# Three stages of an eight-stage transformer kernel put in another order

## The chip, the cores and the metric

One core of one Trainium2 chip runs the whole program. The metric is device time in microseconds (us) from launch to end. TensorE (PE) multiplies matrices into the eight banks of PSUM, VectorE (DVE), ScalarE (ACT) and GpSimd (POOL) work on data in SBUF, and SyncE (SP) issues the DMAs. Each engine runs its own instructions in the order in which they are written; between engines only semaphores order the work. Nothing is scheduled by a tool: the order is that of the code.

## The reference

Four layers, each an attention-like step and a feed-forward step, on 1024 tokens of width 256 (`x`: 4 x 256 x 256). The change touches three of the eight steps.

```python
x = x + _L0_xattn_ref(...)
x = x + _L0_ffn_ref(_layernorm(x), ...)      # l1: changed
x = x + _L1_xattn_ref(...)
x = x + _L1_ffn_ref(...)
x = x + _L2_xattn_ref(_layernorm(x), ctx, ctx, ...)   # l4: changed
x = x + _L2_ffn_ref(...)
x = x + _L3_xattn_ref(_layernorm(x), ctx)    # l6: changed
x = x + _L3_ffn_ref(...)
```

- l1 is a mixture of eight experts. A gate gives each token two experts and two weights (softmax, the two largest, softmax again); every expert is computed for every token, `gelu(x W1 + b1) W2 + b2`, and added with its weight, which is zero for the others.
- l4 is an mLSTM attention of 16 heads. The weight of key t for query s is `exp(log_D - max)` for t up to s and nothing after, times the product q·k; the sums over t are divided by a normalizer, each head is brought to mean 0 and variance 1 and scaled.
- l6 rounds `x` and `ctx` to fp8 values, `x` with one scale per token and 128 columns, multiplies the two and adds the product with its scales.

## The kernel before

Each step is a function (`l0` to `l7`) with one block of code per engine, and every engine meets at the end of a block before the next begins. Tokens lie in eight tiles of 128 (`t`); "two passes" below means that TensorE runs an f32 matmul as two rows of the trace.

**l1.** `ln_pe` turns the normalized tokens. Then TensorE runs the gate (L754), `up(0)` (L763), the transposes of the gate's weights (L782), the products with the bias b2 in the place of a zeroth expert (`down` with `combT`), and then for each expert e `up(e+1)` and `down(e)` (L774). `up` writes banks 3 and 4 and waits for the gelu that empties them; `down` writes banks 5, 6, 0, 1 in turn and waits for the VectorE additions to `x` (L819, L824). Between the gate and the transposes stands a chain of small instructions on VectorE (L797 to L810) with two exponentials on ScalarE. ScalarE's order is: exponentials, copies of the transposed weights (L838), then all gelus (L845).

**l4.** The loop runs over eight units i (a batch and eight of its heads). For a unit TensorE makes four *maxima* (`maxima(n)`, L1756, n = 4·unit + 0..3): each spreads two heads' negated maxima over a bank, 4 or 5 by turns, and waits until the exponentials two groups before have left that bank. ScalarE turns group n into exponentials (L1944, L1946) in one of nine pieces of memory; GpSimd cuts off the future (`causal`, L1674); VectorE multiplies with the products q·k (`weigh`, L1852), which TensorE made into banks 0 to 3 (`products`, L1731). `products(u, 0)` and `products(u, 1)` fill the four banks, `products(u, 2)` reuses them when `weigh(u, 1)` is done, and `products(u+1, 0)` when `weigh(u, 2)` is. `values` (L1770) sums over keys, ScalarE keeps the sums (`keep_sums`, L1955), `turn_sums` (L1779) turns them, and from the fourth unit on VectorE normalizes the unit of three before (`normalize`, L1861 to L1865) between `weigh(i, 2)` and `weigh(i+1, 0)`. The exponentials of unit u ≥ 3 wait for `values(u-3, 1)`, whose memory they take.

**l6.** TensorE turns the eight tiles of the quantized ctx (L2280), ScalarE copies them out (L2299) and after that takes the square root of the variance (L225). VectorE normalizes (L217), takes the maxima per 128 columns (L2245), computes scales, quantizes in five wide steps of 2048 columns (L2204 to L2213), multiplies the small scales (L2257), and then adds the products into `x` tile by tile (L2264) with the statistics for the next step (L2268). TensorE turns the quantized x and multiplies (L2288) into banks 4 and 5 by turns.

Of the kernel before, what the change touches and what calls it, by code (L numbers as in the profile page):

```python
# [12 lines left out]
ALU = mybir.AluOpType  # L13
# [7 lines left out]
P = 128  # L21
# [705 lines left out]
def l1(k):  # L727
# [12 lines left out]
    down_banks = (5, 6, 0, 1)  # L740

    with nc.Block() as block:
# [6 lines left out]
        def _(pe):  # L749
            wait_weights(pe, k, "l1")  # L750
            ln_pe(k, s)
            for t in range(NT):
                for c in range(KC):
                    last = nc.tensor.matmul(bank[2][:, t * M_E:(t + 1) * M_E], k.xnT[:, c, t * P:(t + 1) * P],  # L754
                                            v["gate"][:, c, :], start=(c == 0), stop=(c == KC - 1))
            last.then_inc(gate_full, 1)
# [35 lines left out]
        @block.vector
        def _(dve):
# [18 lines left out]
            for u in range(4 * (M_E + 1)):  # L812
                e, j = divmod(u, 4)
# [4 lines left out]
                if e == 0:  # L818
# [10 lines left out]
        def _(act):  # L829
            ln_act(k, s)  # L830
            wait_weights(act, k, "l1")
            act.wait_ge(sub_ready, 1)
            nc.scalar.activation(prob, lg, ACT.Exp).then_inc(exp_ready, 1)
            act.wait_ge(sub2_ready, 1)
            nc.scalar.activation(lg, comb, ACT.Exp).then_inc(exp2_ready, 1)
            act.wait_ge(combT_full, 1)
# [3 lines left out]
            for g in range(2 * M_E):  # L840
                e, n = divmod(g, 2)
                act.wait_ge(up_full, g + 1)
                if e >= 2:
                    act.wait_ge(down_full, 4 * e)
                nc.scalar.activation(hT[:, e % 2, n * HALF:(n + 1) * HALF], bank[3 + g % 2][:], ACT.Gelu,  # L845
                                     bias=v["b1"][:, e:e + 1]).then_inc(gelu_done, 1)
# [764 lines left out]
def l4(k):  # L1611
# [38 lines left out]
    with nc.Block() as block:  # L1650
# [52 lines left out]
        def _(pe):  # L1703
# [78 lines left out]
            for n in range(4):  # L1782
                maxima(n)
            pe.wait_ge(v1_ready, 1)
            pe.wait_ge(emT_ready, 1)
            for i in range(UN):
# [7 lines left out]
                if i:  # L1794
                    values(i - 1, 0)
# [761 lines left out]
```

## Time and profile before

| | |
|---|---|
| three runs | 1776.11, 1778.11, 1778.55 us; median 1778.11 |
| the profiled execution | 1778.7 us, of which 1776.7 us is the span from the first to the last instruction |
| busy in the span | PE 88%, DVE 65%, ACT 53%, POOL 33% |
| l1 (from the end of the block before to its own) | 113 to 193 us |
| l4 | 981 to 1101 us |
| l6 | 1330.6 to 1369.1 us |
| l7, the last | 1369.4 to 1771.5 us; the rest is the store |

PEclk in a row is the granted TensorE clock as a share of 2.4 GHz. In a row of the timeline "x16" says that sixteen trace rows are merged, and the bracket gives how long the engine had been idle and whose event ended it. A busy PE is not PE at its peak, since ends of matmuls are modelled.

### The profile page before, as it was taken

The numbers are of one execution on the slowest core, as the hardware profiler recorded it, in microseconds if no ns is written. First come the engines' busy times: TensorE is split into PE (matmuls) and PEld (weight loads), VectorE is DVE, ScalarE is ACT, GpSimd is POOL, SyncE is SP. The second block draws the span as 40 slices with busy tenths as digits, with TensorE's granted clock in tenths as the row PEclk, the third lists the DMA queues.
The fourth block names the chain that finished last, engine by engine and source line by source line (L and its number), as shares of the span: only waits on it lengthen the run. The fifth ranks groups of instructions, "written<-read, shape, count | busy, mean of one in ns | idle before, by whom it ended". The sixth has DMA issues, their size and how long they took to land. (4 is left out here: it accounts for less than half of the span.)

```text
span 1776.7 us, 23946 instructions
## 1 busy us (share of the span) xinstructions
PE 1560.2 (88%) x8671; PEld 1194.7 (67%) x8671; DVE 1161.1 (65%) x2385; ACT 936.7 (53%) x1627; POOL 593.1 (33%) x400
## 2 busy tenths in 40 slices
PE   6869979999978889999998773999992999999998
PEld 3546546666654477777776452788881899999997
DVE  5764577676742289899987447445557766666665
ACT  4622345554553488888888552322212566555554
POOL 1000000000001144444444224354420666666664
PEclk9969999999988989899899786899995899999999
DMA  3040100000001000000000500000003111111000
GB/s 137 2 159 1 56 0 1 0 1 0 1 1 71 0 1 1 1 0 1 1 1 1 226 1 1 1 1 1 1 3 119 54 49 46 46 48 48 1 1 24
DMA packets 16548, 49.24 MB, mean 28 GB/s; under 512 B 3880, under 2 KB 4784, under 8 KB 14512
## 3 DMA queue, kind: packets, MB, share of 16 engines
q1 hardware_dynamic: 15280, 47.20, 7.6%
q8 instruction: 69, 1.13, 0.3%
q10 hardware_dynamic: 1152, 0.53, 0.1%
q14 instruction: 47, 0.39, 0.1%
HBM read 46.67 MB, written 1.05 MB: 27 GB/s over the span
## 5 line engine op out<-in xcount | busy, mean ns | idle before, releaser
L2441 DVE SCALAR_TENSOR_TENSOR x_sb<-bank,SC_late_sb,x_sb 128x256 f32<-128x256 f32 x512 | 206.3, 476 | 128.8 <-PE bank L2372 128.8
L2477 POOL TENSOR_TENSOR l_a_lo_sb<-SC_late_sb,l_a_hi_sb 128x512 fp32r<-128x512 f32 x136 | 177.8, 1309 | 63.7 <-ACT SC_late_sb L2462 63.7
L1496 POOL MEMSET ctx_sb<- 90x2048 f32 x1 | 1.8, 1802 | 517.1 <-POOLq L901 517.1
L2457 ACT ACTIVATE SC_late_sb<-bank 128x512 f32<-128x512 f32 x136 | 80.2, 590 | 143.2 <-PE bank L2358 143.2
L2372 PE MATMUL bank<-l_w_hi_sb,l_a_hi_sb 128*128 128x256 f32 x544 | 153.7, 282 | 1.3 <-DVE x_sb L2436 1.3
L2372 PE MATMUL bank<-l_w_hi_sb,l_a_lo_sb 128*128 128x256 f32 x544 | 153.9, 283 | 0.0
L2372 PE MATMUL bank<-l_w_lo_sb,l_a_hi_sb 128*128 128x256 f32 x544 | 153.9, 283 | 0.0
L1510 POOL TENSOR_TENSOR WB_sb<-l_keyexp_sb 128x1035 f32<-128x1035 f32 x32 | 61.6, 1945 | 242.9 <-DVE WB_sb L1451 94.7
L2468 POOL TENSOR_TENSOR l_w_lo_sb<-WA_late_sb,l_w_hi_sb 128x512 fp32r<-128x512 f32 x68 | 88.7, 1305 | 116.5 <-DVE l_w_hi_sb L2394 116.5
L1562 ACT ACTIVATE WA_sb<-bank,l_negm_sb 128x1024 f32<-128x1024 f32 (+1 forms) x96 | 102.6, 1104 | 21.9 <-PE bank L1332 21.8
L2358 PE MATMUL bank<-l_xT_hi_sb,l_w_hi_sb 128*128 128x512 f32 x272 | 107.4, 395 | 0.0
L2358 PE MATMUL bank<-l_xT_lo_sb,l_w_hi_sb 128*128 128x512 f32 x272 | 107.1, 394 | 0.0
L2372 PEld LDWEIGHTS bank<-l_w_hi_sb,l_a_hi_sb 128*128 128x128 f32 x544 | 104.2, 191 | 4.3 <-issue 1.7
L2358 PE MATMUL bank<-l_xT_hi_sb,l_w_lo_sb 128*128 128x512 f32 x272 | 106.3, 391 | 0.0
L2372 PEld LDWEIGHTS bank<-l_w_lo_sb,l_a_hi_sb 128*128 128x128 f32 x544 | 104.2, 191 | 2.6
L2372 PEld LDWEIGHTS bank<-l_w_hi_sb,l_a_lo_sb 128*128 128x128 f32 x544 | 104.2, 191 | 0.0
L2183 POOL TENSOR_TENSOR l_inter_lo_sb<-l_prod_sb,l_inter_hi_sb 128x512 fp32r<-128x512 f32 (+1 forms) x48 | 62.1, 1295 | 110.9 <-DVE l_prod_sb L2096 110.9
L2155 ACT ACTIVATE l_sg_sb<-bank 128x512 f32<-128x512 f32 (+1 forms) x48 | 28.7, 597 | 120.1 <-PE bank L2036 85.4
L2461 ACT ACTIVATE l_a_hi_sb<-SC_late_sb 128x512 fp32r<-128x512 f32 x136 | 86.1, 633 | 4.4
L1332 PE MATMUL bank<-grid_sb,simT_hi_sb 90*128 90x512 f32 x192 | 69.5, 444 | 19.7 <-ACT WA_sb L1562 19.6
L976 PE MATMUL bank<-WB_sb,SC_sb 128*128 128x512 f32 x128 | 67.2, 650 | 21.5 <-ACT WB_sb L1145 21.5
L2462 ACT ACTIVATE SC_late_sb<-SC_late_sb 128x512 f32<-128x512 f32 x136 | 83.5, 614 | 0.0
(400 smaller groups left out, 4198.6 us busy)
## 6 DMA issues: line engine op xcount, KB each, us to landing
WA_late_sb<-experts SPq DMA_DIRECT2D x68, 256.0 KB, 2.6
WB_sb<-l_gu SPq DMA_DIRECT2D x1, 5632.0 KB, 18.5
WB_sb<-l_dn SPq DMA_DIRECT2D x1, 3072.0 KB, 25.7
ctx_sb<-ctx SPq DMA_DIRECT2D x2, 1024.0 KB, 6.7
WB_sb<-l_w SPq DMA_DIRECT2D x2, 1024.0 KB
WA_sb<-l_wq SPq DMA_DIRECT2D x1, 2048.0 KB, 11.3
WA_sb<-l_wo SPq DMA_DIRECT2D x1, 2048.0 KB, 17.9
WB_sb<-l_up_e SPq DMA_DIRECT2D x1, 2048.0 KB, 9.4
```

The lines of the kernel that those rows point to most:

```text
L976: last = nc.tensor.matmul(bank[7][:], val[:, 2 * (t // 2) + tc, kv * P:(kv + 1) * P], pT[:, g % 2, tc, :], start=(tc == 0), stop=(tc == 1))
L1332: last = nc.tensor.matmul(bank[2 * (n % 2) + j][:], simT[part][0:KK, h * P:(h + 1) * P], grid[0:KK, c0:c0 + 512], start=(part == 0), stop= ...
L1562: nc.scalar.activation(p_of(g, h), scores_of(g, h), ACT.Exp, bias=negm[:, g // 2, h:h + 1]).then_inc(e_done, 1)
L2183: nc.gpsimd.tensor_tensor(lo, prod[0:m, q % 2, :], hi.bitcast(F32), ALU.subtract).then_inc(inter_ready, 1)
L2358: last = nc.tensor.matmul(bank[g % 4][:], wt[a][:, i % R_SPLIT, c * R_I:(c + 1) * R_I], xT[b][:, c, n * HALF:(n + 1) * HALF], start=(c == ...
L2372: last = nc.tensor.matmul(bank[4 + u % 4][:, m * D:(m + 1) * D], aT[a][:, i % R_AHEAD, t * P:(t + 1) * P], wt[b][:, i % R_SPLIT, D:2 * D], ...
L2441: last = nc.vector.scalar_tensor_tensor(k.x[:, t, :], src[:, m * D:(m + 1) * D], route[:, t, i - R_SHC:i - R_SHC + 1], k.x[:, t, :], ALU.m ...
L2457: nc.scalar.activation(r[:, g % 4, :], bank[g % 4][:], ACT.Relu).then_inc(relu_used, 1)
L2461: nc.scalar.activation(aT[0][:, i % R_AHEAD, n * HALF:(n + 1) * HALF], r[:, g % 4, :], ACT.Square)
L2462: nc.scalar.activation(sq[:, g % 4, :], r[:, g % 4, :], ACT.Square).then_inc(a_hi_ready, 1)
L2468: nc.gpsimd.tensor_tensor(wt[1][:, i % R_SPLIT, :], expert_raw(k, i), wt[0][:, i % R_SPLIT, :].bitcast(F32), ALU.subtract).then_inc(w_lo_r ...
L2477: nc.gpsimd.tensor_tensor(aT[1][:, i % R_AHEAD, ts], sq[:, g % 4, :], aT[0][:, i % R_AHEAD, ts].bitcast(F32), ALU.subtract).then_inc(a_lo_ ...
```

## The change

- l1: `up(0)` goes ahead of the gate, `up(1)` behind it. The order of the additions is now expert 0, expert 1, the bias, expert 2 and so on (`turns`); `up` runs two experts ahead of `down`, and the transposes of the gate's weights stand behind `down` of expert 0. ScalarE does the gelus of expert 0 ahead of the gate's exponentials and those of expert 1 between them and the copies.
- l4: six maxima stand ahead of the loop where four stood, and in iteration i TensorE makes groups 2 and 3 of unit i+1 and groups 0 and 1 of unit i+2.
- l6: the square root goes to the front of ScalarE, the normalizing and quantizing is done in two halves of four tiles, the multiplication with the scale moves to ScalarE (sixteen activations of 128 columns), TensorE turns and multiplies by halves, and the products take four banks.

```diff
 l1, TensorE
+    turns = [0, 1, BIAS, *range(2, M_E)]
...
             up(0)
-            pe.wait_ge(comb_ready, 1)
             for t in range(NT):
-                last = nc.tensor.transpose(bank[(7, 2)[t // 4]][0:M_E, ...], comb[:, t, :], k.ident[:])
-            last.then_inc(combT_full, 1)
-            pe.wait_ge(combT_ready, 2)
-            down(0, combT[0:M_E, :], v["b2"])
-            for e in range(M_E):
-                if e + 1 < M_E:
-                    up(e + 1)
+                for c in range(KC):
+                    last = nc.tensor.matmul(bank[2][:, t * M_E:(t + 1) * M_E], ...)
+            last.then_inc(gate_full, 1)
+            up(1)
+            for n, e in enumerate(turns):
+                if e == BIAS:
+                    pe.wait_ge(combT_ready, 2)
+                    down(4 * n, combT[0:M_E, :], v["b2"])
+                    continue
                 pe.wait_ge(gelu_done, 2 * e + 2)
-                down(4 * (e + 1), hT[:, e % 2, :], v["w2"][:, e, :])
+                down(4 * n, hT[:, e % 2, :], v["w2"][:, e, :])
+                if e == 0:
+                    pe.wait_ge(comb_ready, 1)
+                    for t in range(NT):
+                        last = nc.tensor.transpose(bank[(7, 2)[t // 4]][0:M_E, ...], comb[:, t, :], k.ident[:])
+                    last.then_inc(combT_full, 1)
+                if e + 2 < M_E:
+                    up(e + 2)
...
 l4, TensorE
-            for n in range(4):
+            for n in range(6):
                 maxima(n)
...
             for i in range(UN):
                 if i + 1 < UN:
-                    maxima(4 * (i + 1))
-                    maxima(4 * (i + 1) + 1)
+                    maxima(4 * (i + 1) + 2)
...
                 products(i, 2)
+                if i + 1 < UN:
+                    maxima(4 * (i + 1) + 3)
                 if i:
                     values(i - 1, 0)
+                if i + 2 < UN:
+                    maxima(4 * (i + 2))
                 if i + 1 < UN:
-                    maxima(4 * (i + 1) + 2)
                     products(i + 1, 0)
                     products(i + 1, 1)
+                if i + 2 < UN:
+                    maxima(4 * (i + 2) + 1)
                 if i:
                     values(i - 1, 1)
-                if i + 1 < UN:
-                    maxima(4 * (i + 1) + 3)
...
 l6, VectorE
+            def quantized(g):
+                c = cols_of(g)
+                dve.wait_ge(scaled_ready, g + 1)
+                for step in range(1, QUANTIZE_STEPS - 1):
+                    quantize(k, step, None, None, scaled[:, c], magic[:, c], None)
+                nc.vector.tensor_tensor(flat(xq_b)[:, c], scaled[:, c], magic[:, c], ALU.subtract).then_inc(xq_ready, 1)
...
+            normalized(0)
+            normalized(1)
+            for g in range(GROUPS):
+                quantized(g)
...
 l6, ScalarE
-            for u in range(2 * NT):
-                if u == NT:
-                    ln_act(k, s, transposed=False)
+            ln_act(k, s, transposed=False)
...
+            for g in range(GROUPS):
+                act.wait_ge(rx_ready, g + 1)
+                for b in range(GT * KC * g, GT * KC * (g + 1)):
+                    last = nc.scalar.activation(scaled[:, b * P:(b + 1) * P], flat(k.xn)[:, b * P:(b + 1) * P], ACT.Copy,
+                                                scale=rx[:, b:b + 1])
+                last.then_inc(scaled_ready, 1)
```

TensorE at the start of l1, before (WB_sb holds the weights; L754 is the gate, L763 `up`, L782 the transposes, L774 `down`):

```order
L754 MATMUL bank<-WB_sb,xnT_sb 128x8 x16
L763 MATMUL bank<-xnT_sb,WB_sb 128x512 x4
L782 MATMUL bank<-ident_sb,SC_sb 8x128 x8
L774 MATMUL bank<-WB_sb,SC_sb 128x256 x8
L763 MATMUL bank<-xnT_sb,WB_sb 128x512 x4
```

and now (L760 is `up`, L779 the gate, L771 `down`, L793 the transposes):

```order
L760 MATMUL bank<-xnT_sb,WB_sb 128x512 x4
L779 MATMUL bank<-WB_sb,xnT_sb 128x8 x16
L760 MATMUL bank<-xnT_sb,WB_sb 128x512 x4
L771 MATMUL bank<-WB_sb,SC_sb 128x256 x8
L793 MATMUL bank<-ident_sb,SC_sb 8x128 x8
```

Between the gate and the transposes that need its result there are now an `up` and a `down` where there was one `up`.

TensorE in iteration 1 of l4, before, from `products(1, 2)` on (L1770 is `values`, four L1756 rows are one group of maxima, the L1731 row of 128x256 is `products(2, 0)` and `products(2, 1)`):

```order
L1731 MATMUL bank<-xnT_sb,SC_l_sb 128x128 x8
L1770 MATMUL bank<-WA_sb,SC_l_sb 32x256 x4
L1770 MATMUL bank<-WA_sb,SC_l_sb 32x128 x4
L1756 MATMUL bank<-l_negM_hi_sb,l_picks_sb 128x256
L1756 MATMUL bank<-l_negM_lo_sb,l_picks_sb 128x256
L1756 MATMUL bank<-l_negM_hi_sb,l_picks_sb 128x256
L1756 MATMUL bank<-l_negM_lo_sb,l_picks_sb 128x256
L1731 MATMUL bank<-xnT_sb,SC_l_sb 128x256 x8
```

and now, from the same instruction on (L1745 products, L1770 maxima, L1784 values):

```order
L1745 MATMUL bank<-xnT_sb,SC_l_sb 128x128 x8
L1770 MATMUL bank<-l_negM_hi_sb,l_picks_sb 128x256
L1770 MATMUL bank<-l_negM_lo_sb,l_picks_sb 128x256
L1770 MATMUL bank<-l_negM_hi_sb,l_picks_sb 128x256
L1770 MATMUL bank<-l_negM_lo_sb,l_picks_sb 128x256
L1784 MATMUL bank<-WA_sb,SC_l_sb 32x256 x4
L1784 MATMUL bank<-WA_sb,SC_l_sb 32x128 x4
L1770 MATMUL bank<-l_negM_hi_sb,l_picks_sb 128x256
L1770 MATMUL bank<-l_negM_lo_sb,l_picks_sb 128x256
L1770 MATMUL bank<-l_negM_hi_sb,l_picks_sb 128x256
L1770 MATMUL bank<-l_negM_lo_sb,l_picks_sb 128x256
L1745 MATMUL bank<-xnT_sb,SC_l_sb 128x256 x8
```

Two groups of maxima stand between the two products where one stood; the groups are of later heads.

ScalarE in l6, before (L2299 copies turned tiles, L225 is the square root and its table):

```order
L2299 ACTIVATE SC_late_sb<-bank 128x2x128 [waits l0_rows_ready] x8
L225 ACT_TABLE_LOAD
L225 ACTIVATE ln_std_sb<-ln_var_sb 128x8 [waits l0_ln_var_ready]
L2299 ACTIVATE SC_late_sb<-bank 128x2x128 [waits l0_rows_ready] x8
```

and now (L2363 copies, L2372 multiplies by the scale; semaphores bear the name of their first user):

```order
L225 ACT_TABLE_LOAD
L225 ACTIVATE ln_std_sb<-ln_var_sb 128x8 [waits l0_ln_var_ready]
L2363 ACTIVATE SC_late_sb<-bank 128x2x128 [waits l0_rows_ready] x8
L2372 ACTIVATE SC_late_sb<-xn_sb,SC_late_sb 128x128 [waits l0_kproj_full]
L2372 ACTIVATE SC_late_sb<-xn_sb,SC_late_sb 128x128 x7
```

The table and the square root have passed the eight copies, and the scaling stands between the two sets of copies.

## Rows read from the trace of the kernel before

**Rows 1.** Busy time in two stretches: start:end, length, engines, clock, DMA

```profile
120.00:131.00 11.00, 10.94 (x37) 8.67 (x38) 2.04 (x15) 1.54 (x3) 0.00 (x0) 0.50 1.00 422
980.00:1101.00 121.00, 76.28 (x756) 53.05 (x756) 66.28 (x117) 57.53 (x157) 37.10 (x39) 0.77 0.20 83
```

**Rows 2.** Timeline of l1 on TensorE: start, duration, engine, line, form, idle before

```profile
120.06 6.99 PE L754 MATMUL bank<-WB_sb,xnT_sb 128*128 128x8 f32 x32 [0.47 <-ACT xnT_sb L229]
126.90 5.86 PE L763 MATMUL bank<-xnT_sb,WB_sb 128*128 128x512 f32 x8
132.57 0.77 PEld L782 LDWEIGHTS bank<-ident_sb,SC_sb 128*8 128x8 f32 x8 [0.64 <-DVE SC_sb L810]
134.79 3.96 PE L774 MATMUL bank<-WB_sb,SC_sb 8*128 8x256 f32 x16 [1.15 <-ACT SC_sb L838]
138.68 5.10 PE L763 MATMUL bank<-xnT_sb,WB_sb 128*128 128x512 f32 x8
147.07 3.60 PE L763 MATMUL bank<-xnT_sb,WB_sb 128*128 128x512 f32 x8
184.94 7.07 PE L774 MATMUL bank<-WB_sb,SC_sb 128*128 128x256 f32 x32
```

**Rows 3.** Timeline of l4, `products(i, 2)` of units 0, 1, 3 and 4

```profile
1005.29 1.24 PE L1731 MATMUL bank<-xnT_sb,SC_l_sb 32*128 32x128 f32 x16 [0.74 <-DVE WA_sb L1852]
...
1014.69 0.73 PE L1731 MATMUL bank<-xnT_sb,SC_l_sb 32*128 32x128 f32 x16 [1.24 <-DVE WA_sb L1852]
...
1034.46 0.73 PE L1731 MATMUL bank<-xnT_sb,SC_l_sb 32*128 32x128 f32 x16 [1.23 <-DVE WA_sb L1852]
...
1045.30 0.73 PE L1731 MATMUL bank<-xnT_sb,SC_l_sb 32*128 32x128 f32 x16 [1.95 <-DVE WA_sb L1852]
```

**Rows 4.** Timeline of l4, pieces of units 2 and 3 on three engines

```profile
1027.95 1.65 PE L1731 MATMUL bank<-xnT_sb,SC_l_sb 32*128 32x256 f32 x16
1028.06 0.47 ACT L1944 ACTIVATE WA_sb<-bank,SC_l_sb 128x256 f32<-128x256 f32 x1 [2.76 <-PE bank L1756]
...
1029.04 0.38 ACT L1946 ACTIVATE WA_sb<-bank,SC_l_sb 128x128 f32<-128x128 f32 x1
1029.53 0.86 PE L1770 MATMUL bank<-WA_sb,SC_l_sb 128*32 128x256 f32 x16
...
1040.44 0.38 PE L1756 MATMUL bank<-l_negM_hi_sb,l_picks_sb 128*128 128x256 f32 x1
...
1041.01 0.60 PE L1779 MATMUL bank<-ident_sb,WA_sb 128*128 128x128 f32 x4
...
1042.90 2.35 DVE L1852 TENSOR_TENSOR WA_sb<-bank,WA_sb 128x1024 f32<-128x1024 f32 x2
```

**Rows 5.** Timeline of l6 on VectorE and ScalarE

```profile
1330.61 0.23 DVE L2241 CAST SC_late_sb<-ident_sb 128x128 bf16<-128x128 f32 x1 [0.30 <-PEq L2012]
...
1331.42 0.17 DVE L213 TENSOR_SCALAR ln_var_sb<-ln_mv_sb 128x8 f32<-128x8 f32 x1
...
1334.33 1.28 ACT L225 ACT_TABLE_LOAD   x1
...
1336.11 2.67 DVE L217 TENSOR_SCALAR xn_sb<-x_sb,ln_mv_sb,ln_rstd_sb 128x256 f32<-128x256 f32 x8
...
1341.84 2.29 DVE L2204 TENSOR_TENSOR SC_late_sb<-xn_sb,SC_late_sb 128x2048 f32<-128x2048 f32 x1
1344.17 1.23 DVE L2207 TENSOR_SCALAR SC_late_sb<-SC_late_sb 128x2048 int32<-128x2048 int32 x1
...
1351.34 0.17 DVE L2251 TENSOR_SCALAR SC_late_sb<-SC_late_sb 128x16 f32<-128x16 f32 x1
...
1356.04 1.25 DVE L2264 SCALAR_TENSOR_TENSOR x_sb<-bank,SC_late_sb,x_sb 128x128 f32<-128x128 f32 x4 [3.06 <-PE bank L2288]
...
1368.64 0.43 DVE L2268 BATCH_NORM_STATS2 ln_stats_sb<-x_sb 128x6 f32<-128x256 f32 x1
```

**Rows 6.** Groups by line: a ScalarE activation of 128 columns in SBUF (step l2)

```profile
L1111 ACT ACTIVATE WB_sb<-SC_sb 128x128 f32<-128x128 f32 x32 | 9.4, 298 | 8.0 <-DVE SC_sb L1018 8.0
```

More of the change, by code:

```diff
@@ L751, in _ @@
             ln_pe(k, s)
[L752 to L756, printed above, removed]
             def up(e):
@@ L831, in _, with gelus @@
             wait_weights(act, k, "l1")
+            def gelus(e):
+                for n in range(2):
+                    g = 2 * e + n
+                    act.wait_ge(up_full, g + 1)
+                    if e >= 2:
+                        act.wait_ge(down_full, 4 * (turns.index(e - 2) + 1))
+                    nc.scalar.activation(hT[:, e % 2, n * HALF:(n + 1) * HALF], bank[3 + g % 2][:], ACT.Gelu,
+                                         bias=v["b1"][:, e:e + 1]).then_inc(gelu_done, 1)
+            gelus(0)
             act.wait_ge(sub_ready, 1)
@@ L839, in _ @@
                                      ).then_inc(combT_ready, 1)
[L840 to L846, printed above, removed]
+            for e in range(2, M_E):
+                gelus(e)
 def l2_views(k):
@@ L2240, in _ @@
             chain = k.dve_chain
+            for t in range(NT):
+                last = nc.vector.bn_aggr(k.ln_mv[:, t, :], k.ln_stats[:, t, :])
+            chain.done(last)
+            nc.vector.tensor_scalar(k.ln_var[:], k.ln_mv[:, :, 1], 1e-5, None, ALU.add).then_inc(s["ln_var_ready"], 1)
             nc.vector.tensor_copy(identb, k.ident[:]).then_inc(identb_ready, 1)
-            ln_dve(k, s, have_stats=True)
-            dve.wait_ge(s["xn_ready"], NT)
-            xb = k.xn[:].rearrange("p t (c d) -> p (t c) d", d=P)
@@ L2245, in _ @@
-            chain.done(nc.vector.tensor_reduce(ax, xb, AX.X, ALU.max, apply_absolute_value=True))
-            chain.done(nc.vector.tensor_scalar(ax, ax, 1e-4, None, ALU.max))
-            chain.done(nc.vector.reciprocal(rx, ax))
-            chain.done(nc.vector.tensor_scalar(rx, rx, FP8_MAX, None, ALU.mult))
-            for step in range(QUANTIZE_STEPS):
-                quantize(k, step, flat(k.xn), rx, scaled, magic, flat(xq_b))
-            nc.vector.tensor_scalar(ax, ax, 1.0 / FP8_MAX, None, ALU.mult).then_inc(xq_ready, 1)
@@ L2257, in _, with grown @@
                     last = nc.vector.tensor_tensor(comb[:, t, :, nb], ax[:, 2 * t:2 * t + 2], aw[:, j:j + 2], ALU.mult)
-            chain.done(last)
-            for t in range(NT):
+                return last
+            def grown(t):
                 dve.wait_ge(o_full, t + 1)
@@ L2268, in _ @@
                 nc.vector.bn_stats(k.ln_stats[:, t, :], k.x[:, t, :])
+            normalized(0)
+            normalized(1)
+            for g in range(GROUPS):
+                quantized(g)
+            for t in range(NT):
+                last = products(t)
+            chain.done(last)
+            for t in range(NT):
+                grown(t)
         @block.tensor
```

82 lines of the change are left out of this document (60 added, 22 removed).

## The prediction, written before the changed kernel ran

> **What bounds the kernel now.** I read the clock by stretch first, then the timeline of the three changed steps on the engines that wait, and last the groups by line for one price. Engines meet at the end of every step: VectorE's first instruction of l6 was released by the meeting, not by data [rows 5]. So a step that ends earlier moves all that follows, and each step is worth what its own longest line of waits loses; the three add up. No step's DMAs move: the loads are issued at the same places.
>
> In l1 the line is TensorE itself. From 147.07 to 184.94 it makes six `up` and five `down` without a gap, 37.87 / 11 = 3.44 us each [rows 2]. What is lost lies ahead of that: the gate takes 6.99 us and `up(0)` 5.86 at a granted clock of 0.50, which is 1.2 GHz [rows 1, 2]; then 1.15 us of waiting for ScalarE's copies, a bias of 3.96 and an `up(1)` of 5.10 us [rows 2].
>
> In l4 the line is a ring through four engines. `products(i, 2)` starts at 1005.29, 1014.69, 1034.46 and 1045.30 for units 0, 1, 3 and 4 [rows 3]: periods of 9.40, then twice 9.88, then 10.84 us. Each start was released by VectorE's `weigh` [rows 3], that by the mask, that by the last exponentials, and these waited for maxima behind `values` and `products` (ScalarE idle 2.76 us before 1028.06 [rows 4]). From unit 3 on there is a second ring: `turn_sums` at 1041.01 + 0.60, the normalizer, the two `weigh` (2.35 us from 1042.90), and `products(4, 2)` at 1045.30 [rows 3, 4]. The granted clock over the step is 0.77 [rows 1].
>
> In l6 the line is VectorE: it waits for a square root whose table load begins only at 1334.33, normalizes from 1336.11, quantizes, waits 3.06 us for TensorE and begins the additions at 1356.04 [rows 5].
>
> **l6, worth 7.4 us.** At the front of ScalarE's block, 1330.6, the load ends at 1330.6 + 1.28 = 1331.9; the variance is there, since in the kernel before it ended at 1331.42 + 0.17 behind another copy. Normalizing began 1336.11 - 1334.33 - 1.28 = 0.50 us after the load, so now at 1332.4, 3.7 us earlier [rows 5]. Eight copies that the square root passes are awaited by nobody until much later.
>
> VectorE's work for each half of four tiles: 2.67 / 2 = 1.34 for normalizing; the reduction like the wide 2.29 us instruction, of which 0.17 is what a 16-column one takes, so (2.29 - 0.17) / 2 + 0.17 = 1.23; four small instructions at 0.2; some 0.1 between them: 3.5, twice 7.0, to 1339.4. Quantizing a half: two at (1.23 - 0.17) / 2 + 0.17 = 0.70, two at 1.23, with gaps 3.95; twice 7.9, to 1347.3. The scale products lay between 1351.34 and the start of a 3.06 us wait at 1352.98; without the two small ones 1.3 us, so the additions begin at 1348.6 instead of 1356.04 [rows 5]. From there to the end nothing changes: 1368.64 - 1356.04 over 8 tiles is 1.6 us each on VectorE without a wait, and four banks give it no more. Gain 7.4 us.
>
> The scaling, 2.29 us on VectorE, becomes sixteen activations of 0.30 us (the nearest row, also 128 columns from SBUF [rows 6]): 2.4 us for a half. The first half may start about 1335.8 and is done at 1338.2, under VectorE's second normalizing, which ends at 1339.4; the second starts at 1339.3 and is done at 1341.7, under the first quantizing. If that cover went, it would cost at most 2.4 us. TensorE's turns and products of the first half lie under the second. From below: half-width instructions at half price save another 0.6; from above, a load that first waits for the variance and copies that hold ScalarE cost 1.4. So 6 to 8.
>
> The load is followed by the square root within those 0.50 us [rows 5]. The Trainium skill, "ScalarE: Activation LUTs", section "What ACT_TABLE_LOAD costs", puts a switch at about 2.66 us, a load of 1283 ns and a drain of about 1380. By that the earlier root would be worth 2.3 us instead of 3.7, and l1's additional switch would hold ScalarE 2.66 us, which `down(0)` would just cover. The trace shows the load without the drain, and the sum goes by the trace.
>
> **l1, worth 3.4 us.** The edit takes no instruction away except that ScalarE loads one table more. `up(0)` now starts at 120.06. At half clock it costs 2 x 3.44 = 6.9 and ends at 127.0. If the clock rises where it rose (still 0.50 to 131 [rows 1]), 4.0 us of gate run at the low price and the remaining 43% of 6.99 us at about half of theirs, 1.5: 132.5. `up(1)` and `down(0)` follow at 3.44 each, to 139.4. The gate's chain took from 127.05 to 132.57 [rows 2], 5.5 us, so it is ready at 138.0 and hidden; the second gelu table and two gelus fall in the same stretch. Transposes 1.0, then six `up` and eight `down`, 14 x 3.44 = 48.2: 188.6 instead of 184.94 + 7.07 = 192.0. Gain 3.4. Bounds: if the clock rises within `up(0)`, as it did when that ran from 126.9, and stays, `up(0)` and the gate together cost some 9.5 us instead of 12.5 and the step gains 6; if it is low again by `up(1)`, which then costs 5.10 as now, 1.7.
>
> **l4, worth 6.5 us.** *Ahead of the loop:* the sixth group of maxima was also made ahead of `products(0, 2)`; only a seventh is added, about 0.2 us later. *Units 0 to 3:* the exponentials of unit i+1 no longer wait for the maxima behind `values`, so that ring is open. What is left is TensorE's list and one wait. With rows 3 and 4: products 0.73, `values` twice 0.86, three maxima at 1041.01 - 1040.44 = 0.57, products of 1.65: 5.8 us; then the exponentials two units on, which wait for the end of `values(i-1, 1)` because they take its memory, 1029.04 + 0.38 - 1028.06 = 1.36; then the fourth maxima 0.57. Together 7.7 instead of 9.88, twice: 4.3 us. From unit 0 to 1 there are no `values` and no such wait; VectorE's ring counts (products, one `weigh` of 1.2, products, another `weigh`): some 5.2, at the low clock of that stretch 6.5 instead of 9.40: 2.9 us. Sum 7.0.
>
> *Units 3 to 7:* the second ring stays whole. From `products(3, 2)` to the end of `turn_sums` is 1041.61 - 1034.46 = 7.15 us, then 3.69 to the next. There is one group of maxima more in the 7.15, and the ring gets longer by up to 0.57, or shorter by 0.7 if all its TensorE pieces run at the high prices (0.73 + 3 x 0.57 + 2 x 0.86 + 1.65 + 0.60 = 6.4). The last such period has one group fewer. I take 0.35 x 3 - 0.57 = 0.5 us lost. So 7.0 - 0.5 = 6.5. What is late next there is `normalize`, and the head of the following iteration waits on ScalarE within VectorE's 3.69. Bounds: 10 if the late periods get 0.7 shorter each and the early ones lose the 1.36; 1 if the ring of exponentials closes again in units 1 to 3 and the late ones pay 0.57 each.
>
> **Sum.** 7.4 + 3.4 + 6.5 = 17.3. The profiled execution took 1778.7 us, 2.0 of it outside the span, which I leave; 1778.7 - 17.3 = 1761.4. It lies 0.6 above the median 1778.11, so on the scale of the medians 1760.8.
>
> **Rivals.**
> *The attention step gives nothing* (the late ring pays back what the early units gain). For it: five of eight starts hang on `turn_sums`, which now has more ahead of it; against: periods of 9.9 in the early units had no such wait. 1778.1 - 7.4 - 3.4 = 1767.3.
> *The clock holds* from within l1's `up(0)` on and through l4's late units: 7.4 + 6 + 10 = 23.4, 1754.7. For it: TensorE has fewer waits early; against: each late period still has about 2 us of idle TensorE ahead of its products [rows 3].
> *Slower:* l4 falls to half clock throughout. The same 16 rows of `products(i, 2)` took 1.24 us in the slow start and 0.73 later [rows 3], a factor of 1.7. The late ring is then 6.4 x 1.7 + 3.7 = 14.6 instead of 10.84, four times +3.8; the early period 5.8 x 1.7 + 1.36 + 1.0 = 12.2 instead of 9.9, three times +2.3: 22 us lost against 10.8 gained elsewhere, 1789. It outweighs the gains when the step's mean clock comes down from 0.77 to about 0.6. The Trainium skill, "TensorE: Matmul & The Clock Gate", section "What's actually happening", says that the slow clock is the default state, which activity lifts and idleness brings back; by it longer idle stretches at the end of each unit would be dear. The trace agrees in that l4's 0.77 is a mixture of the two levels [rows 1].
> *The change doesn't do what it says*: the new order is in the instruction lists, so only a wait can undo it; that is the first rival.
>
> **How the numbers follow.** The forecast has 0.57 (1756.5 to 1765), nothing from l4 0.22 (1765 to 1770), the clock holds 0.17 (1751 to 1756.5), slower 0.04. The range 1754 to 1768 leaves out the slow case and a part of the second and third. 0.2% is 3.6 us, about what a measurement of this kernel tells from none. The first three are faster by more than that; half of the last lies within it: faster 0.96, same 0.02, slower 0.02.
>
> **What would show it.** l6: the first additions about 17.5 us after the step's start instead of 25.4, no VectorE idle beyond 1 us but for the root. l1: 72.0 us from `up(0)` to the last `down` down to about 68.5, with no TensorE wait for ScalarE's copies. l4: periods of `products(i, 2)` near 6.5, 7.7, 7.7 and then unchanged near 11. The forecast fails if the early periods stay above 9, if additions in l6 wait for TensorE, or if another step changes by over 2 us.

## The result and the profile after

Three runs of the changed kernel took 1762.41 us at the median (1762.22 to 1763.36) against 1778.11: a ratio of 0.9911, 95% interval 0.9896 to 0.9925. The gain is 15.7 us; the forecast was 17.3, 1760.8 us. The profiled execution took 1763.4 us, 1761.6 of it span.

Where the time went, from the first instruction of one step's own lines to that of the next, by the timelines of the two profiled executions:

| | l0 | l1 | l2 | l3 | l4 | l5 | l6 | l7 to the end |
|---|---|---|---|---|---|---|---|---|
| change, us | +0.2 | -4.4 | +1.0 | 0.0 | -5.7 | +1.0 | -7.9 | +0.6 |
| forecast | 0 | -3.4 | 0 | 0 | -6.5 | 0 | -7.4 | 0 |

The three edited steps gained 17.9 us, 0.6 more than the forecast, and the untouched ones gave 2.9 back. Together that is the 15.0 us between the two spans.

**l1.** The timeline of TensorE after, which answers to [rows 2] (start, duration, line, operands, form, idle before):

```profile
120.25 5.92 PE L760 MATMUL bank<-xnT_sb,WB_sb 128*128 128x512 f32 x8 [0.47 <-ACT xnT_sb L229]
126.01 3.63 PE L779 MATMUL bank<-WB_sb,xnT_sb 128*128 128x8 f32 x32
129.50 3.68 PE L760 MATMUL bank<-xnT_sb,WB_sb 128*128 128x512 f32 x8
133.02 3.62 PE L771 MATMUL bank<-WB_sb,SC_sb 128*128 128x256 f32 x16
136.47 1.04 PE L793 MATMUL bank<-ident_sb,SC_sb 128*8 128x128 f32 x8
137.34 3.60 PE L760 MATMUL bank<-xnT_sb,WB_sb 128*128 128x512 f32 x8
...
147.76 9.05 PE L771 MATMUL bank<-WB_sb,SC_sb 8*128 8x256 f32 x32
...
180.74 7.07 PE L771 MATMUL bank<-WB_sb,SC_sb 128*128 128x256 f32 x32
```

After `up(0)` none of these rows has an idle time: the gate, `up(1)`, `down(0)`, the transposes and `up(2)` follow one another, and the wait of 1.15 us for ScalarE's copies is gone. From 120.25 to 187.81 are 67.6 us instead of 72.0. But the gate takes 3.63 us where it took 6.99, for the same 32 rows, since the clock rose at 124.75, while `up(0)` ran; in the kernel before it rose at 131.3. Windows of l1's beginning, of a place in l2 and of l5's beginning (the clock is the third number from the end; the first row answers to [rows 1]):

```profile
120.00:131.00 11.00, 10.75 (x44) 6.73 (x45) 0.90 (x5) 4.39 (x6) 0.00 (x0) 0.78 1.00 420
223.00:228.00 5.00, 4.65 (x23) 3.56 (x24) 4.31 (x8) 3.20 (x5) 0.00 (x0) 0.66 0.00 0
1092.55:1132.55 40.00, 29.25 (x112) 22.78 (x113) 22.93 (x65) 14.35 (x28) 13.15 (x7) 0.64 0.00 1
```

The same two places in the kernel before, which ran some 4 us later in l2 and 8.8 us later in l5:

```profile
227.00:232.00 5.00, 3.85 (x25) 2.67 (x26) 4.51 (x8) 3.54 (x6) 0.00 (x0) 1.00 0.00 0
1101.34:1141.34 40.00, 29.25 (x116) 22.79 (x117) 23.75 (x67) 14.35 (x28) 13.25 (x7) 0.67 0.00 1
```

l2 has a stretch of low clock that it did not have, and the first 40 us of l5 run at 0.64 instead of 0.67, worth 40 x 0.03 = 1.2 us at full speed. Over the whole step the time at the low clock grew from 27.3 to 30.7 us in l2 and from 26.7 to 28.9 in l5. That goes with the 1.0 us that each of them lost.

**l4.** All eight `products(i, 2)` after, which answer to [rows 3]:

```profile
1002.64 1.24 PE L1745 MATMUL bank<-xnT_sb,SC_l_sb 32*128 32x128 f32 x16
...
1009.33 0.73 PE L1745 MATMUL bank<-xnT_sb,SC_l_sb 32*128 32x128 f32 x16 [0.88 <-DVE WA_sb L1868]
...
1017.01 0.73 PE L1745 MATMUL bank<-xnT_sb,SC_l_sb 32*128 32x128 f32 x16
...
1024.87 0.73 PE L1745 MATMUL bank<-xnT_sb,SC_l_sb 32*128 32x128 f32 x16
...
1035.99 1.17 PE L1745 MATMUL bank<-xnT_sb,SC_l_sb 32*128 32x128 f32 x16 [1.93 <-DVE WA_sb L1868]
...
1048.10 1.24 PE L1745 MATMUL bank<-xnT_sb,SC_l_sb 32*128 32x128 f32 x16 [2.86 <-DVE WA_sb L1868]
...
1059.95 1.23 PE L1745 MATMUL bank<-xnT_sb,SC_l_sb 32*128 32x128 f32 x16 [1.92 <-DVE WA_sb L1868]
...
1070.84 1.24 PE L1745 MATMUL bank<-xnT_sb,SC_l_sb 32*128 32x128 f32 x16 [4.71 <-DVE WA_sb L1868]
```

Periods of 6.69, 7.68 and 7.86 us, forecast 6.5, 7.7 and 7.7, where the kernel before had 9.40, 9.64 and 10.13. Two of these starts wait for nothing; the maxima just ahead of each had waited 1.6 us for ScalarE. ScalarE's wait ahead of the exponentials of unit 3 now ends with `values` (L1784), as the prediction has it, where in the kernel before it ended with maxima ([rows 4]: 2.76 us):

```profile
1014.93 0.47 ACT L1960 ACTIVATE WA_sb<-bank,SC_l_sb 128x256 f32<-128x256 f32 x1 [2.81 <-PE bank L1784]
```

Then 11.12, 12.11, 11.85 and 10.89, 45.97 together, where the same four took 1080.39 - 1034.46 = 45.93 before: each is released by `weigh` again. The two starts of the kernel before that [rows 3] does not have:

```profile
1024.33 0.73 PE L1731 MATMUL bank<-xnT_sb,SC_l_sb 32*128 32x128 f32 x16 [1.23 <-DVE WA_sb L1852]
...
1080.39 1.24 PE L1731 MATMUL bank<-xnT_sb,SC_l_sb 32*128 32x128 f32 x16 [5.14 <-DVE WA_sb L1852]
```

What stands ahead of that release in unit 4, on three engines:

```profile
1042.83 0.66 PE L1793 MATMUL bank<-ident_sb,WA_sb 128*128 128x128 f32 x4
...
1043.52 0.17 DVE L1877 SCALAR_TENSOR_TENSOR l_nrm_sb<-bank,SC_l_sb 128x16 f32<-128x16 f32 x1 [4.95 <-PE bank L1793]
...
1045.70 2.35 DVE L1868 TENSOR_TENSOR WA_sb<-bank,WA_sb 128x1024 f32<-128x1024 f32 x2
```

VectorE is idle for 4.95 us until `turn_sums`, normalizes, and only then weighs for `products(5, 2)` at 1048.10. This is the second ring of the prediction, whole as forecast.

The clock changed too. Windows over the first three periods and over the last four, of the kernel before:

```profile
1005.29:1034.46 29.17, 22.14 (x209) 15.76 (x209) 11.03 (x9) 16.29 (x51) 6.96 (x9) 0.77 0.07 29
1034.46:1080.39 45.93, 31.57 (x328) 21.96 (x329) 22.74 (x39) 21.25 (x63) 14.75 (x18) 0.81 0.00 1
```

and over the first three of the changed kernel:

```profile
1002.64:1024.87 22.23, 17.73 (x209) 12.97 (x209) 10.74 (x9) 15.58 (x49) 6.96 (x9) 0.94 0.07 29
```

The early periods run at 0.94 instead of 0.77. So their gain is that of shorter waits and of a higher clock together.

**l6.** VectorE and ScalarE after, which answer to [rows 5]:

```profile
1322.84 0.65 DVE L2269 BATCH_NORM_AGGREGATE ln_mv_sb<-ln_stats_sb 128x2 f32<-128x6 f32 x8 [0.30 <-PEq L2028]
...
1324.41 0.20 DVE L2275 RECIPROCAL ln_rstd_sb<-ln_std_sb 128x8 f32<-128x8 f32 x1 [0.51 <-ACT ln_std_sb L225]
1324.65 1.38 DVE L2279 TENSOR_SCALAR xn_sb<-x_sb,ln_mv_sb,ln_rstd_sb 128x256 f32<-128x256 f32 x4
1326.06 1.22 DVE L2284 TENSOR_REDUCE SC_late_sb<-xn_sb 128x8 f32<-128x1024 f32 x1
...
1331.42 0.69 DVE L2223 TENSOR_SCALAR SC_late_sb<-SC_late_sb 128x1024 int32<-128x1024 int32 x1
...
1340.38 1.25 DVE L2308 SCALAR_TENSOR_TENSOR x_sb<-bank,SC_late_sb,x_sb 128x128 f32<-128x128 f32 x4
```

```profile
1322.81 1.28 ACT L225 ACT_TABLE_LOAD   x1 [15.66 <-PEq L2028]
...
1327.96 2.44 ACT L2372 ACTIVATE SC_late_sb<-xn_sb,SC_late_sb 128x128 f32<-128x128 f32 x8 [0.39 <-DVE SC_late_sb L2287]
1331.35 2.45 ACT L2372 ACTIVATE SC_late_sb<-xn_sb,SC_late_sb 128x128 f32<-128x128 f32 x8 [0.94 <-DVE SC_late_sb L2287]
```

The table load starts with the step, normalizing 1.8 us into it instead of 5.5, and the additions 17.54 us into it instead of 25.43, without a wait in front. The two halves of the scaling take 2.44 and 2.45 us and end before VectorE needs them (it begins to quantize the first at 1331.42, the second at 1335.28).

### The profile page after: what moved, and what is told of

The parts are those of the page before. It is cut to its first block and busy times, and to the rows that moved or that the text cites. A ratio compares the mean times of both kernels' runs of the same rounds, so it can differ in the third digit from the quotient of the medians.

```text
span 1761.6 us, 23984 instructions
## 1 busy us (share of the span) xinstructions
PE 1558.1 (88%) x8671; PEld 1193.8 (68%) x8671; DVE 1159.2 (66%) x2393; ACT 942.9 (54%) x1644; POOL 593.1 (34%) x400
## 3 DMA queue, kind: packets, MB, share of 16 engines
q8 instruction: 70, 1.15, 0.3%
## 5 line engine op out<-in xcount | busy, mean ns | idle before, releaser
L2447 PEld LDWEIGHTS bank<-l_w_lo_sb,l_a_hi_sb 128*128 128x128 f32 x544 | 104.2, 191 | 2.6
L2447 PEld LDWEIGHTS bank<-l_w_hi_sb,l_a_lo_sb 128*128 128x128 f32 x544 | 104.2, 191 | 0.0
```

What stands on the lines that cost most here:

```text
L2447: last = nc.tensor.matmul(bank[4 + u % 4][:, m * D:(m + 1) * D], aT[a][:, i % R_AHEAD, t * P:(t + 1) * P], wt[b][:, i % R_SPLIT, D:2 * D], ...
```

## The experiments

Times are medians, with the ratio to runs of the kernel before on the same chip (1777.9 to 1778.9 us) and its 95% interval. A gain over the kernel before is worked out from the ratio. Differences from the changed kernel, or between two experiments, are differences of medians, some of them from different chips. Step lengths are of the profiled executions, counted as in the first table.

**One step at a time.** Three kernels have the diff of one step alone: `l1`, `l4` or `l6` as in the change, the other two as before.

> The kernel before with the new order of l1 alone. Theory: the steps add up, and the changed kernel's l1 is 4.4 us shorter (67.6 instead of 72.0 us from the first up to the end of the last down); of this l2 and l3 give about 1 us back, because TensorE's granted clock is low for one stretch more in them. Then the median is 3.0 to 3.5 us below the kernel before, near 1775. Rival: the 1 us that the changed kernel loses in l2 and l3 has nothing to do with l1's new order; then the whole 4.2 to 4.4 us arrive at the end, 1773.8.

Measured: 1775.71, ratio 0.9986 (0.9977 to 0.9994), a gain of 2.5 us (1.1 to 4.1). Twelve runs lie between 1771.7 and 1780.0. In the profiled one l1 is 69.2 us long, l2 lost 1.5, and l4, whose code is that of before, took 117.5 instead of 120.6. The theory's 3.0 to 3.5 us lie within the interval, the rival's 4.2 to 4.4 just above it. But one step of unchanged code differs by more than the whole gain, and the single runs differ by 8 us: the runs on l1's clock below take this up. For l4 the late periods show where its 3.1 us went: the same four as above, in this kernel of the old order, took 42.9 us instead of 45.9, at a clock of 0.88 instead of 0.81:

```profile
1032.08:1075.01 42.93, 28.55 (x328) 20.00 (x329) 22.74 (x39) 21.25 (x63) 14.76 (x18) 0.88 0.00 1
```

> The kernel before with the new order of l4 alone. Theory: periods of products(i, 2) of 6.7, 7.7, 7.9 us in the first units instead of 9.4, 9.6, 10.1, late ones of 11 to 12 as before, a tail 0.8 us longer; l4 is 5.6 us shorter and l5 gives about 1 us back, since its slow beginning lasts longer: 4.6 us below the kernel before, 1773.5. Rival: l5 pays nothing when l1 is as before, 5.6 us, 1772.5. Second rival: l4's gain in the changed kernel came from another phase of the clock, and alone the early periods stay above 9: under 2 us.

Measured: 1775.12, ratio 0.9978 (0.9969 to 0.9987), 3.9 us. l4 is 5.63 us shorter and l5 1.01 longer, as the theory has it; its 4.6 us lie within the interval. l1, here in the old order, took 74.8 us instead of 73.2.

> The kernel before with the new l6 alone. Theory: the additions begin 17.5 us after the step's start instead of 25.4, all of it reaches the end but for 0.5 us in l7: 7.4 to 7.9 us below the kernel before, 1770.5. Rival: the earlier end of l6 is lost in l7, whose first products then run longer at the low clock: under 6 us.

Measured: 1770.87, ratio 0.9954 (0.9942 to 0.9967), 8.2 us. l6 is 7.87 us shorter: the theory. The three gains add up to 14.6, against 15.7 together.

**l4's late ring.** Edit on the changed kernel:

```diff
+            weigh(0, 0)
+            weigh(0, 1)
             for i in range(UN):
-                weigh(i, 0)
-                weigh(i, 1)
...
                 weigh(i, 2)
+                if i + 1 < UN:
+                    weigh(i + 1, 0)
+                    weigh(i + 1, 1)
                 if i >= 3:
                     normalize(i - 3, 7)
```

> The changed kernel with one more edit in l4: VectorE weighs the first two pieces of unit i+1 before it normalizes unit i-3, so that these no longer wait for turn_sums at the end of TensorE's list. Theory: the late periods (11.1, 12.1, 11.9, 10.9 us) are set by the ring turn_sums, normalize, weigh, products. With the ring open they fall to about 8.5, somewhat above the early 7.7, since turn_sums still takes 0.66 us of TensorE: 4 x 3 = 12 us less; if the last period and the tail give some back, 8 to 12 us, 1750 to 1754. Rival: the late periods are set by the exponentials, which wait for values(i-1, 1) to free their memory, or by GpSimd's mask; then they stay above 10.5 and the gain is under 3 us, above 1759.

Measured: 1753.17, ratio 0.9861 (0.9849 to 0.9874), 9 us below the changed kernel. VectorE and TensorE of this kernel in units 4 and 5:

```profile
1038.42 0.73 PE L1745 MATMUL bank<-xnT_sb,SC_l_sb 32*128 32x128 f32 x16
...
1042.66 2.35 DVE L1868 TENSOR_TENSOR WA_sb<-bank,WA_sb 128x1024 f32<-128x1024 f32 x2 [2.07 <-PE bank L1745]
...
1043.93 0.66 PE L1793 MATMUL bank<-ident_sb,WA_sb 128*128 128x128 f32 x4
...
1046.27 0.73 PE L1745 MATMUL bank<-xnT_sb,SC_l_sb 32*128 32x128 f32 x16
```

The weighing at 1042.66 now runs beside `turn_sums` at 1043.93. The last four periods are 9.13, 7.85, 10.64 and 7.20 us, 34.8 instead of 46.0, and l4 is 104.2 us long instead of 114.9. The rival (the exponentials or the mask) is out. The clock over these four periods is 0.95 instead of 0.81, so here too a part of the gain may be the clock's; no run separates the two.

**l4's early ring.** Edit on that kernel: TensorE's `values(i - 1, 1)` moves up, directly behind `values(i - 1, 0)`.

> The kernel weigh_first (VectorE weighs before it normalizes) with one more move in l4: TensorE makes values(i-1, 1) right behind values(i-1, 0), ahead of the products of unit i+1. Theory: what is left of the early ring is the exponentials two units on, which wait for the end of values(i-1, 1) and for which TensorE then waits 1.6 us in every unit (periods 7.7 and 7.9). They start up to 2.3 us earlier, the wait goes, and a period falls to TensorE's list of 6.5 to 7 us: 3 to 5 us less than weigh_first, 1749. Rival: the products of unit i+1 come 0.86 us later, VectorE weighs later, and products(i+1, 2) waits for that: periods of 8.5, some 3 to 5 us more than weigh_first, 1757.

Measured: 1750.35, ratio 0.9839 (0.9825 to 0.9853), an interval that touches that of weigh_first. l4 is 3.0 us shorter again, 101.2, and 101.3 in the two kernels below that have the same l4. Its products of units 1 to 4:

```profile
1013.40 0.73 PE L1745 MATMUL bank<-xnT_sb,SC_l_sb 32*128 32x128 f32 x16 [0.85 <-DVE WA_sb L1867]
...
1020.50 0.73 PE L1745 MATMUL bank<-xnT_sb,SC_l_sb 32*128 32x128 f32 x16 [1.42 <-DVE WA_sb L1867]
...
1027.60 0.73 PE L1745 MATMUL bank<-xnT_sb,SC_l_sb 32*128 32x128 f32 x16 [1.38 <-DVE WA_sb L1867]
...
1034.70 0.73 PE L1745 MATMUL bank<-xnT_sb,SC_l_sb 32*128 32x128 f32 x16 [0.95 <-DVE WA_sb L1867]
```

Periods of 7.10 us each, where weigh_first has 7.67, 7.87 and 9.13; so what was left of the early ring was the wait of the exponentials for `values(i-1, 1)`, as the prediction has it. Taking it away gives 0.6 to 0.8 us a period and not its 1.36, since the rival was right in one thing: `weigh` is late now, by 0.85 to 1.42 us.

**l1's order against l1's clock.** In the kernel before and in the changed kernel TensorE gets idle products ahead of l1, whose results nobody reads:

```diff
             output(3, 3)
+            keep_warm(k, 9)
...
+            keep_warm(k, 2)
             wait_weights(pe, k, "l1")
...
+def keep_warm(k, n):
+    for _ in range(n):
+        k.nc.tensor.matmul(k.bank[4][:], k.ident[:], k.ctxT[:, 0, 0:HALF], start=True, stop=True)
```

> The kernel before, in which TensorE gets eleven idle products (the identity by 512 columns, into a bank that nobody reads) for the 10.5 us in which it waited ahead of l1, so that the clock may stay up. Theory (clock): in six executions l1 is 0.5 us longer for each us of it at the low clock, and without any such stretch it is 65.9 us from its first gate or up to l2's first instruction in the old order and 64.8 in the new. So the granted clock stays at 1.00 from 105 to 130 us, and l1 falls from 73.2 to 66 or 67; with the transposes ahead of it 6 to 8 us less in all, 1771. Rival: the clock falls all the same, since the transposes and the waits after the idle products leave it too little to do; then l1 stays at 72 to 75 and the time within 1.5 us of the kernel before.

Measured: 1777.42, ratio 0.9993 (0.9984 to 1.0001): no gain that could be told, which is the rival's forecast of the time. The clock was up to 121 us and then low again. l1 fell to 71.1 us, not to 66.

> The changed kernel with the same eleven idle products ahead of l1. Theory (clock): l1 is 65 to 66 us instead of 68.8, only about 1.1 us less than in the old order with the same products: the wait for ScalarE's copies is all that the new order itself takes away, and what more it gained in its profiled execution was the clock's rise. Time 3 to 5 us below the changed kernel, 1758. Rival (order): the new order itself is worth 3.4 to 4.4 us, so this one's l1 is that much shorter than the old order's with the same products, near 62.

Measured: 1758.85, ratio 0.9893 (0.9878 to 0.9908), 3.6 us below the changed kernel (the two intervals overlap). l1 is 68.2 us. Windows of this kernel ahead of l1, in `up(0)` and the gate, and behind the gate:

```profile
108.00:119.00 11.00, 8.79 (x30) 3.80 (x28) 8.29 (x31) 2.86 (x10) 0.00 (x0) 1.00 0.43 131
119.00:125.00 6.00, 5.99 (x31) 4.07 (x31) 0.00 (x0) 3.83 (x4) 0.00 (x0) 1.00 0.91 363
125.00:133.00 8.00, 8.00 (x20) 4.19 (x20) 3.20 (x20) 2.48 (x4) 0.00 (x0) 0.57 1.00 423
```

The idle products hold the clock up ahead of l1 and through `up(0)`; it falls at 125.6, near the end of the gate. In both kernels the clock part of the theory was too hopeful. As they stand the two l1 differ by 2.9 us, between the theory's 1.1 and the rival's 3.4 to 4.4; that the order part of the theory holds is seen only when each length is freed of its time at the low clock, in all executions together. "Low" is the time within l1 at a granted clock of 0.50, and the last column is l1's length less half of it:

| l1 in | order | length | low | length - low / 2 |
|---|---|---|---|---|
| before | old | 73.2 | 14.7 | 65.8 |
| only_l4 | old | 74.8 | 17.1 | 66.3 |
| only_l6 | old | 73.4 | 15.2 | 65.8 |
| before_warm | old | 71.1 | 10.2 | 66.0 |
| after | new | 68.8 | 7.9 | 64.8 |
| only_l1 | new | 69.2 | 8.9 | 64.8 |
| weigh_first | new | 72.5 | 15.5 | 64.7 |
| values_early | new | 72.5 | 15.6 | 64.7 |
| root_late (below) | new | 72.3 | 15.1 | 64.7 |
| scale_dve (below) | new | 69.3 | 9.0 | 64.8 |
| after_warm | new | 68.2 | 6.8 | 64.8 |
| weigh_warm (below) | new | 69.9 | 10.2 | 64.8 |
| best (below) | new | 66.5 | 3.4 | 64.8 |

The whole of l1 in weigh_first, then in best, as windows: the same 248 products, 6 us apart by the clock alone.

```profile
120.49:192.99 72.50, 71.29 (x248) 47.33 (x249) 33.63 (x88) 16.43 (x24) 0.00 (x0) 0.89 0.18 75
```

```profile
118.79:185.33 66.54, 65.34 (x248) 44.53 (x248) 33.61 (x88) 16.21 (x24) 0.00 (x0) 0.97 0.21 86
```

So the order takes away 1.0 to 1.5 us (65.8 to 66.3 less 64.7 or 64.8), about the wait of 1.15 us [rows 2]; the other 3 us or so of the 4.4 are the clock's, which the same code meets in one execution and not in the next. Without idle products the low time was 14.7 to 17.1 us in three executions of the old order, and in six of the new 7.9 to 9.0 three times and 15.1 to 15.6 three times. Whether the new order itself makes the short ones more frequent is not shown.

**l6's two parts.** First the square root behind the eight copies again, with the cast of the identity in front:

```diff
-            ln_act(k, s, transposed=False)
...
             for u in range(NT):
                 turned(u)
+            ln_act(k, s, transposed=False)
```

> The changed kernel with the square root of l6 behind ScalarE's eight copies again and the cast of the identity in front again. Theory: normalizing then begins 5.5 us after the step's start instead of 1.8, and as VectorE has no wait after it, l6 is 3.7 us longer: 1766.1. Rival: part of the 3.7 is hidden since the additions then no longer start ahead of something else, under 2 us; or the copies hold ScalarE longer than before and it is over 5 us.

Measured: 1766.25, ratio 0.9948 (0.9934 to 0.9961); three of its five runs lie at 1766 and two at 1771. The profiled one is of the two, and its l1 has 15.1 us of low clock. l6 is 4.07 us longer, as its VectorE shows:

```profile
1326.59 0.23 DVE L2268 CAST SC_late_sb<-ident_sb 128x128 bf16<-128x128 f32 x1 [0.30 <-PEq L2028]
...
1332.19 0.20 DVE L2275 RECIPROCAL ln_rstd_sb<-ln_std_sb 128x8 f32<-128x8 f32 x1 [4.55 <-ACT ln_std_sb L225]
```

Then the scaling back on VectorE, as two `tensor_tensor` of 1024 columns in `quantized(g)`, and ScalarE's sixteen activations out:

> The changed kernel with the scaling of l6 back on VectorE, as two instructions of half the width. Theory: each takes about 1.23 us and VectorE is the line, so l6 is 2.4 to 2.6 us longer, 1764.9. Rival: the scaling on ScalarE was not fully hidden, or VectorE waits for TensorE at the additions anyway; then under 1 us.

Measured: 1766.38, ratio 0.9931 (0.9918 to 0.9943); l6 is 2.55 us longer, two instructions of 1.23 and 1.22 us; the whole time is 4.0 us longer by the medians, 1.4 us of which are not l6's. Both theories hold within l6. Their sum, 6.6, is not the whole 7.9: the remaining 1.3 us are put down to VectorE's wait of 3.06 us for TensorE [rows 5], which the halves remove, less the small instructions that they add. That part was not tried by itself.

**The clock elsewhere, and a faster kernel.** In weigh_first the eleven idle products go ahead of l1, and idle products of the identity also stand at l4's end, at l5's start and between l6's last products and l7's first, 88 matmuls of 128 columns.

> The kernel weigh_first with idle products of the identity on TensorE ahead of l1 (as in after_warm), in l4's tail and l5's beginning (64 of 128 columns), and between l6's last products and l7's first (24). Theory: the gates of l1 and l5 take 7.0 us at the low clock and 3.6 at the high; with the clock up l1 gives 3 us, l5 another 4 to 6 (its gate 3.5, the turning of its input 1, the first products at the low clock 1), l7 1 to 4: 1740 to 1746. Rival: the gate's products with 8 columns let the clock fall again, as they did ahead of l1, so that l5 gains its turning alone, and the idle products in l6 run at the low clock and raise nothing: 1748 to 1751. Second rival: the idle products, at the low clock, end after the step and hold it up: above 1753.

Measured: 1750.02, ratio 0.9838 (0.9825 to 0.9852). That is 3.2 us below weigh_first, with intervals that touch. The profiled executions of the two differ by 7.4 us in span, 3.6 of them up to l1 and 2.6 in it; l5 was as long as in the changed kernel, l7 0.8 us shorter. Windows of l5's first and of its gate and first products:

```profile
1086.00:1092.00 6.00, 3.91 (x31) 3.11 (x30) 6.00 (x9) 2.17 (x8) 3.77 (x2) 1.00 0.01 3
1095.00:1109.00 14.00, 13.32 (x48) 11.94 (x49) 3.83 (x22) 3.78 (x6) 0.00 (x0) 0.50 0.00 0
```

The clock is up ahead of the turning of l5's input and low when the gate and the products come that it should help: the first rival.

The kernel `best` is values_early with the idle products ahead of l1.

> values_early (l4 with both moves) and the eleven idle products ahead of l1. Theory: the two are in different steps and add up. values_early's median is 1750.4; ahead of l1 the idle products gave 3.6 us in the changed kernel and 3.2 in weigh_warm: 1747. Rival: what the idle products give lies within what l1's clock does from one execution to the next; then 1750.

Measured: 1746.48 (1744.89 to 1750.26), ratio 0.983 (0.9814 to 0.9846): 31 us below the kernel before and 16 below the changed one. Here the clock stayed up through the gate. Against values_early (ratio 0.9839) the intervals overlap, so what the idle products give in this kernel is not told from the rival.

In `gate_mixed` the gate's products stand in pairs ahead of each half of `up(0)` and `up(1)`, the transposes and the bias one expert later:

```diff
-    turns = [0, 1, BIAS, *range(2, M_E)]
+    turns = [0, 1, 2, BIAS, *range(3, M_E)]
...
                     for c in range(KC):
+                        if e < 2:
+                            gate(2 * g + c)
```

> As best, and in l1 the gate's 16 products of 8 columns no longer stand together: two of them go ahead of each of the eight 512-column products of the first two ups; the transposes and the bias stand one expert later. Theory: in after_warm and weigh_warm the clock was up until the gate ran and then low for 6.8 us; with the gate spread out it stays up, the stretch of low clock in l1 goes, and l1 falls from 68 or 70 to 65 or 66 us: 2 to 4 us less than best. Rival: the gate's products cost the same wherever they stand, and the clock falls for another reason (the waits in the turning of l1's input): the same as best, within 1 us. Second rival: the weights of the experts come late behind the later softmax and TensorE waits for VectorE: slower than best.

Measured: 1748.52, ratio 0.9833 (0.9819 to 0.9848): the same as best within the intervals. l1 is 69.1 us long, not 65 or 66, and 2.6 longer than in best. Its clock:

```profile
119.00:152.00 33.00, 32.30 (x128) 20.75 (x128) 13.35 (x44) 11.51 (x16) 0.00 (x0) 1.00 0.42 173
152.00:163.00 11.00, 11.00 (x34) 8.40 (x34) 5.50 (x11) 0.69 (x1) 0.00 (x0) 0.69 0.00 0
```

Up through the spread gate, then low from 155.3 to 162.2 us, from near the end of the bias through most of `down` of the next expert (the two took 10.7 us together). That is 6.8 us of low clock where best has 3.4, and freed of it l1 is 65.7 us, 0.9 more than in best; TensorE waits 0.68 us for a gelu ahead of `up(2)`. But best had the clock up through an unspread gate, so this does not show that spreading did it. Inconclusive.

## Why the prediction was right, and where its sizes were off

**l6, forecast 7.4, measured 7.9.** Right by its own steps: root 3.7 (3.69 between the profiles, 4.07 when undone alone), no wait of VectorE after it, ScalarE's scaling hidden. The sum had the additions 18.0 us into the step (1348.6 less 1330.6), the list of signs 17.5; they came at 17.54. The bound from below gave a reason, half-width instructions at half price, which is not what happened: they took 1.22, 1.23 and 0.69 us, the sum's own 1.23 and 0.70. What the sum had too large were the small instructions and the gaps: 6.8 us for normalizing where it has 7.0, 7.7 for quantizing where it has 7.9.

**l4, forecast 6.5, measured 5.7.** The early units gained 2.71 + 1.96 + 2.27 = 6.94 of 7.0, the late ones lost 0.04 instead of 0.5: the waits of both rings were read rightly, and weigh_first and values_early each opened the wait that was named. That the sum of 7.7 for an early period came out so well is in part luck: TensorE's list took 5.4 us where it has 5.8 (products of 1.16 us, not the 1.65 of a row at a lower clock), and the wait 1.62 where it has 1.36. The larger mis-sized terms lie at the ends. The start lost 0.47 instead of 0.2 (989.26 to 1005.29 before, 986.14 to 1002.64 after), and from `products(7, 2)` to l5's first instruction took 21.71 us instead of 20.95, a term that the sum does not have; `turn_sums` there ran 1.97 us for eight transposes where it had 1.09. The clock's mean over l4 was 0.80, neither the held clock nor the half clock of the rivals.

How much of this is the order and how much the clock is not settled. The early gain belongs to the new order: in the four profiled executions of the old one these three periods take 29.2 us at 0.76 or 0.77, in the seven that have the new one with `values` where the change put it 22.2 to 22.8 at 0.91 to 0.94. But no execution has the old order at the high clock there, so that the ring's own share of the 7 us stays open. The late periods and the end do go by the execution: the old order's late four took 45.9 us twice, 44.3 (before_warm) and 42.9 (only_l1), and its end 20.9 or 21.0 three times and 21.7 in before_warm, while the new order's end took 21.05 in after_warm. So "lost 0.04" and the term of 0.77 hold for the two executions compared. l4 as a whole is 114.9 us long in all five executions of the changed order and 117.5 to 120.6 in the four of the old: a gain of 2.6 to 5.7.

**l1, forecast 3.4, measured 4.4, and for the wrong reason in part.** No wait for the copies, `down(0)` and `up(2)` in sequence: as forecast. But the step "if the clock rises where it rose" took one execution's clock for a property of the program. Here it rose within `up(0)`, the condition of the upper bound: `up(0)` and the gate took 9.25 us where the sum has 12.4. Then it was low once more, from 152.06 to 155.47, and the fourteen `up` and `down` from 137.34 on took 50.5 us where the sum has 48.2. That the two errors leave 1.0 us is luck. The order's own part is 1.0 to 1.5 us; what else l1 gains is 0 to 3 us by the execution. Alone the edit was timed at 2.5 us (1.1 to 4.1), inside the bounds of 1.7 to 6; the interval takes in the 3.4.

**"The three add up".** They do, at each step's end, but l2, l5 and l7 do not simply follow: shifted against the clock's stretches they lost 1.0, 1.0 and 0.6 us. None passed the 2 us that the text set as a sign of failure; together they are the largest term that was missing. l5 lost 1.0 with the new l4 alone, and not with the new l1 or l6 alone; but it lost nothing in after_warm, which has the new l4, and 0.5 in before_warm, which has the old one. l2 goes with its low time in every execution: 346.8 us with 23.9 of it, 348.4 and 348.6 with 27.3, 349.2 to 349.5 with 30.7, 349.7 to 350.1 with 34.1. What fixes where the low stretches fall is not shown.

**The rivals.** "The attention step gives nothing" supposed that the late ring pays back the early gain: it paid 0.04 in the pair compared. "The clock holds" did not happen in l4. "Slower" did not either: `products(1, 2)` to `products(3, 2)` ran at 0.73 us.

## What to carry to other kernels

Where a loop is set by a ring through several engines, look at what stands between the last wait and the release on each engine's list: one line moved on VectorE was worth more than all of l4's new order on TensorE. Before a step's gain is put down to an order, look at the step in several executions. Where TensorE has no gaps, as in l1, its length times the granted clock is the order's part; where it waits, as in l4, compare only executions with the same clock. A step that nobody edits may still change by a microsecond when what is ahead of it gets shorter.

## What the runs showed of the hardware

The low clock's share of l1 differs between executions of the same order without idle products ahead of it from 7.9 us (after) to 15.6 (values_early), and each us of it costs half a us when TensorE has no gaps: 64.7 to 64.8 us remain in all nine executions whose l1 has the new order. In after_warm and weigh_warm the clock fell during the gate, which it did not in best; within or behind the bias it was low in the other executions of the new order, but not in after_warm. What decides it stays open.
